# A general path that isn't taken: one skip over it, or three

### Which function is being tuned?

```python
wp = wfts @ ft_w.T + ft_b          # wfts, bfts: 1024 x 5120, nearly all 0, some 1
bp = bfts @ ft_w.T + ft_b          # ft_w: 257 x 5120
w, wpsqt = wp[:, :256], wp[:, 256:]
b, bpsqt = bp[:, :256], bp[:, 256:]
acc = stm * concat([w, b], 1) + (1 - stm) * concat([b, w], 1)
x = crelu(acc)                     # crelu: clip to 0 .. 1
x = crelu(x @ l1_w.T + l1_b)       # 512 -> 32
x = crelu(x @ l2_w.T + l2_b)       # 32 -> 32
x = x @ l3_w.T + l3_b              # 32 -> 1
return x + (wpsqt + bpsqt) * (stm - 0.5)
```

### What does the change do?

TensorE's general path becomes three parts, each behind its own test of the flag's value (which is read once, as before): the products of phase 0, the layers of phase 0, the products of phase 1 with the last waits. The loop over 10 chunks with 24 products in its body becomes a loop over 20 slots with 12 products, in both phases; the load queue and VectorE loop by slots too. The load queue takes the weights from a new array, laid out by slots. The diff, without two hunks that only change an argument list and a semaphore's name:

```diff
@@ -135,7 +135,7 @@
         psq_w = sb("psq_w", [P, KT, PSQ_M], BF16)
         psq_rest = sb("psq_rest", [P, 2, KT], F32)
         psq_bias = sb("psq_bias", [P, 1], F32)
-        psq_slow = sb("psq_slow", [P, KC], F32)
+        psq_slow = sb("psq_slow", [P, KS], F32)
         ones = sb("ones", [P, P], F32)
         pick = sb("pick", [P, HID + 2 * QUARTERS - 1], F32)
         side = sb("side", [P, BATCH], F32)
@@ -433,11 +433,10 @@
                 sp.wait_ge(psq_added, KS * psq_before(SLOTS))
                 sp.wait_ge(lo_ready, NCH)
                 for phase in range(PHASES):
-                    with sp.Fori(0, NCH) as c:
-                        sp.wait_ge(g_chunk_done, c + (NCH * phase + 1))
-                        sp.dma_start(w_raw[:, 0], w[c]).then_inc(g_landed, 16)
-                        for h in range(CH_SLOTS):
-                            sp.dma_start(x_raw[:, h], x[c * CH_SLOTS + (phase * PER + h)]).then_inc(g_landed, 16)
+                    with sp.Fori(0, PER) as s:
+                        sp.wait_ge(g_slot_done, s + (PER * phase + 1))
+                        sp.dma_start(w_raw[:, 0, 0:KS], w_slots[s]).then_inc(g_landed, 16)
+                        sp.dma_start(x_raw[:, 0], x[s + phase * PER]).then_inc(g_landed, 16)
             sp.wait_ge(y_ready[1], 1)
             sp.dma_start(unit_rows(1), y_last[:, :]).then_inc(out_landed[1], 16)
             sp.wait_ge(out_landed[0], 16)
@@ -638,9 +637,9 @@
                             PSQ_BANKS[phase] + i for i in range(BLKS)]:
                         nc.vector.memset(bank[:, b, :], 0.0).then_inc(g_zeroed, 1)
                     nc.vector.memset(psq_acc[:, :, :], 0.0).then_inc(g_zeroed, 1)
-                    with dve.Fori(0, NCH) as c:
-                        dve.wait_ge(g_chunk_done, c + (NCH * phase + 1))
-                        nc.vector.tensor_copy(psq_slow[:, :], con[:, bass.ds(c * KC + C_WP, KC)]).then_inc(g_psq_w_ready, 1)
+                    with dve.Fori(0, PER) as s:
+                        dve.wait_ge(g_slot_done, s + (PER * phase + 1))
+                        nc.vector.tensor_copy(psq_slow[:, :], con[:, bass.ds(s * KS + C_WP, KS)]).then_inc(g_psq_w_ready, 1)
                     dve.wait_ge(g_phase_done, phase + 1)
                     dve.wait_ge(g_zeroed, (2 * MT + BLKS + 1) * (phase + 1))
                     dve_drain(dve, phase, g_drained)
@@ -692,34 +691,33 @@
                                                 start=(first == FIRST_PAIR), stop=(first == LAST_PAIR))
                 done.then_inc(psq_taken, 1)
 
-            def pe_general(pe):
-
-                pe.sem_inc(g_chunk_done, 1)
-                for phase in range(PHASES):
-                    pe.wait_ge(g_zeroed, (2 * MT + BLKS + 1) * (phase + 1))
-                    with pe.Fori(0, NCH) as c:
-                        pe.wait_ge(g_landed, c * (16 * (1 + CH_SLOTS)) + 16 * (1 + CH_SLOTS) * (NCH * phase + 1))
-                        pe.wait_ge(g_psq_w_ready, c + (NCH * phase + 1))
-                        for k in range(KC):
-                            for b in range(BLKS):
-                                moving = x_raw[:, k // KS, k % KS, b * COLS:(b + 1) * COLS]
-                                for m in range(MT):
-                                    nc.tensor.matmul(bank[:, acc_bank(phase, m, b), :], w_raw[:, 0, tile_place(k), m * P:(m + 1) * P],
-                                                     moving, start=False, stop=False, skip_group_check=True)
-                                last = nc.tensor.matmul(bank[0:1, PSQ_BANKS[phase] + b, :], psq_slow[:, k:k + 1],
-                                                        moving, start=False, stop=False, skip_group_check=True)
-                        last.then_inc(g_chunk_done, 1)
-                    pe.wait_ge(g_chunk_done, NCH * (phase + 1) + 1)
-                    pe.sem_inc(g_phase_done, 1)
-                    if phase == 0:
-                        pe.wait_ge(hidden0_ready[2], MT)
-                        pe_psq(pe, 2)
-                        for m in range(MT):
-                            last = pe_l1(pe, m, 0, BLKS, m == 0)
-                        last.then_inc(l1_done[2], 1)
-                        pe_l2(pe, 2)
-                pe.wait_ge(hidden2_ready[2], 1)
-                pe.wait_ge(g_cast_zeroed, SPREAD)
+            def pe_general_phase(pe, phase):
+
+                if phase == 0:
+                    pe.sem_inc(g_slot_done, 1)
+                pe.wait_ge(g_zeroed, (2 * MT + BLKS + 1) * (phase + 1))
+                with pe.Fori(0, PER) as s:
+                    pe.wait_ge(g_landed, s * (2 * 16) + 2 * 16 * (PER * phase + 1))
+                    pe.wait_ge(g_psq_w_ready, s + (PER * phase + 1))
+                    for kk in range(KS):
+                        for b in range(BLKS):
+                            moving = x_raw[:, 0, kk, b * COLS:(b + 1) * COLS]
+                            for m in range(MT):
+                                nc.tensor.matmul(bank[:, acc_bank(phase, m, b), :], w_raw[:, 0, kk, m * P:(m + 1) * P],
+                                                 moving, start=False, stop=False, skip_group_check=True)
+                            last = nc.tensor.matmul(bank[0:1, PSQ_BANKS[phase] + b, :], psq_slow[:, kk:kk + 1],
+                                                    moving, start=False, stop=False, skip_group_check=True)
+                    last.then_inc(g_slot_done, 1)
+                pe.wait_ge(g_slot_done, PER * (phase + 1) + 1)
+                pe.sem_inc(g_phase_done, 1)
+
+            def pe_general_layers(pe):
+                pe.wait_ge(hidden0_ready[2], MT)
+                pe_psq(pe, 2)
+                for m in range(MT):
+                    last = pe_l1(pe, m, 0, BLKS, m == 0)
+                last.then_inc(l1_done[2], 1)
+                pe_l2(pe, 2)
 
             pe.wait_ge(warm_set, 1)
             for _ in range(WARM):
@@ -791,7 +789,13 @@
                         pe.wait_ge(flag_ready, 1)
                         general = pe.value_load(flag[0:1, 0:1], min_val=0, max_val=1)
                         with pe.If(general == 1):
-                            pe_general(pe)
+                            pe_general_phase(pe, 0)
+                        with pe.If(general == 1):
+                            pe_general_layers(pe)
+                        with pe.If(general == 1):
+                            pe_general_phase(pe, 1)
+                            pe.wait_ge(hidden2_ready[2], 1)
+                            pe.wait_ge(g_cast_zeroed, SPREAD)
             pe_l3(pe, 0)
             pe_biases(pe)
             for m in range(MT):
@@ -824,6 +828,7 @@
     x = x.reshape(SLOTS, P, KS, WIDE)
     ft_w = np.asarray(L0_rec_ft_w)
     w = np.ascontiguousarray(feature_blocks(ft_w[0:HALF])[:, :, ::-1])
+    w_slots = np.ascontiguousarray(ft_w[0:HALF].reshape(HALF, PER, KS, P).transpose(1, 3, 2, 0))
     slab = np.concatenate([w[0][:, KC - KS:].reshape(P, -1), x[0][:, 0]], axis=1)
     consts = np.zeros((P, C_ALL), np.float32)
     consts[:, C_FTB:C_FTB + MT] = np.asarray(L0_rec_ft_b)[0:HALF].reshape(MT, P).T
@@ -842,7 +847,7 @@
     consts[:, C_WP:C_ALL] = ft_w[HALF].reshape(KT, P).T
 
     nc = bacc.Bacc("TRN2", target_bir_lowering=False, num_devices=1)
-    arrays = {"slab": slab, "x": x, "w": w, "consts": consts, "stm": np.ascontiguousarray(np.asarray(r_stm).reshape(BATCH))}
+    arrays = {"slab": slab, "x": x, "w": w, "w_slots": w_slots, "consts": consts, "stm": np.ascontiguousarray(np.asarray(r_stm).reshape(BATCH))}
     args = [nc.dram_tensor(name, a.shape, F32, kind="ExternalInput").ap() for name, a in arrays.items()]
     out = nc.dram_tensor("out", (BATCH, 1), F32, kind="ExternalOutput").ap()
     build(nc, *args, out)
```

More of the change, by code:

```diff
@@ L114, with build @@
 PAIRS = pairs_until(SLOTS)
-def build(nc, slab, x, w, consts, stm, out):
+def build(nc, slab, x, w, w_slots, consts, stm, out):
     with ExitStack() as ctx:
@@ L224, in build @@
         g_psq_w_ready = sem("g_psq_w_ready")
-        g_chunk_done = sem("g_chunk_done")
+        g_slot_done = sem("g_slot_done")
         g_phase_done = sem("g_phase_done")
```

### What did one profiled run look like?

One profiled execution on the slowest core, in us unless ns is written; L12 is line 12 of the kernel. 1 busy time (PEld: TensorE's weight loads), 2 busy tenths in 40 slices (PEclk: granted clock), 3 DMA queues, 4 the chain that ended last, 5 costly groups with the idle time before them and its releaser, 6 DMA issues.

```text
span 165.1 us, 2093 instructions
## 1 busy us (share of the span) xinstructions
PE 159.2 (96%) x791; PEld 125.9 (76%) x791; DVE 141.2 (86%) x159; ACT 122.6 (74%) x79; POOL 2.2 (1%) x10
## 2 busy tenths in 40 slices
PE   6799999999999999999999999999999999999993
PEld 2386868888888886888888887888888888787871
DVE  0347697999995599999999999999999999977782
ACT  3148398999889999989999999969785996402110
POOL 5000000000000000000000000000000000000000
PEclk9999999999999999999999999999999999999999
DMA  4999999999999997999999663999888900000000
GB/s 131 299 408 411 410 417 416 427 408 404 427 423 419 415 419 244 387 423 421 415 425 421 272 248 83 413 324 345 359 324 326 385 2 0 2 0 4 4 1 1
DMA packets 8251, 48.12 MB, mean 291 GB/s; under 512 B 936, under 2 KB 1072, under 8 KB 3760
## 3 DMA queue, kind: packets, MB, share of 16 engines
q1 hardware_dynamic: 8152, 47.58, 72.6%
q10 hardware_dynamic: 88, 0.40, 1.0%
HBM read 47.97 MB, written 0.00 MB: 291 GB/s over the span
## 4 chain that ended last, share of the span: by engine, by line
PE 90%; DMA 5%; SPq 2%; DVE 1%; issue 0%
PE bank L676 86%; DMA raw<-x 5%; PE bank L353 2%; PE bank L690 1%; SPq L403 1%; PE bank L362 0%; PE bank L337 0%; DVE x_cast L575 0%; SPq L380 0%; SPq L389 0%; SPq L407 0%; PE bank L344 0%; PE bank L369 0%; PE bank L340 0%; PE bank L373 0%
## 5 line engine op out<-in xcount | busy, mean ns | idle before, releaser
L676 PE MATMUL bank<-x_cast,w_hi 128*128 128x512 f32 x320 | 100.7, 392 | 1.6 <-DVE x_cast L575 1.4
L676 PE MATMUL bank<-x_cast,w_lo 128*128 128x512 f32 x320 | 99.9, 389 | 0.0
L543 DVE SCALAR_TENSOR_TENSOR psq_acc<-raw,con,psq_acc 128x1024 f32<-128x1024 f32 x64 | 78.2, 1277 | 0.2 <-DMA raw<-x 0.2
L469 ACT ACTIVATE low_bits<-raw 128x4096 uint8<-128x4096 uint16 x20 | 72.3, 3616 | 2.0 <-DMA raw<-x 1.8
L676 PEld LDWEIGHTS bank<-x_cast,w_hi 128*128 128x128 f32 x320 | 59.6, 188 | 16.3 <-issue 2.0
L676 PEld LDWEIGHTS bank<-x_cast,w_lo 128*128 128x128 f32 x320 | 60.1, 188 | 12.6
L476 ACT CAST x_cast<-raw 128x2048 fp32r<-128x2048 f32 x19 | 36.3, 1910 | 9.5 <-PE bank L676 7.0
L531 DVE CAST x_cast<-raw 128x2048 fp32r<-128x2048 f32 x16 | 19.5, 1220 | 0.2 <-DMA raw<-x 0.2
L523 DVE TENSOR_TENSOR w_lo<-raw,w_hi 128x1024 fp32r<-128x1024 f32 x9 | 11.0, 1220 | 5.6 <-ACT w_hi L460 5.6
L575 DVE CAST x_cast<-raw 128x1024 fp32r<-128x1024 f32 (+1 forms) x11 | 6.9, 642 | 10.0 <-DMA raw<-slab 6.7
L460 ACT CAST w_hi<-raw 128x1024 fp32r<-128x1024 f32 x9 | 9.4, 1049 | 5.7 <-DMA raw<-w 5.7
(11 more groups left out here) (52 smaller groups left out, 30.4 us busy)
## 6 DMA issues: line engine op xcount, KB each, us to landing
raw<-x SPq DMA_DIRECT2D x35, 1024.0 KB, 7.5
raw<-x SPq DMA_DIRECT2D x9, 512.0 KB, 10.4
raw<-w SPq DMA_DIRECT2D x9, 512.0 KB, 9.5
side<-stm SPq DMA_DIRECT2D x1, 512.0 KB, 11.5
raw<-slab SPq DMA_DIRECT2D x1, 384.0 KB, 4.1
raw<-slab ACTq DMA_DIRECT2D x1, 384.0 KB, 5.9
raw<-w SPq DMA_DIRECT2D x1, 256.0 KB, 6.5
con<-consts SPq DMA_DIRECT2D x1, 249.0 KB, 9.8
```

Of the source, the lines that this page charges most:

```text
L469: nc.scalar.activation(low_bits[:, :, :], words.rearrange("p k (n h) -> p k n h", h=2)[:, :, :, 0], ACT.Copy, accum_out=low_sums[:, pair:p ...
L543: done = nc.vector.scalar_tensor_tensor(acc, x_raw[:, s % RING, kk], weight, acc, ALU.mult, ALU.add)
L676: return nc.tensor.matmul(bank[:, acc_bank(s // PER, m, b), :], (w_hi, w_lo)[part][:, tile_place(k), m * P:(m + 1) * P], x_cast[:, s % CAS ...
```

### How fast was the old version?

| | before |
|---|---|
| median of 3 runs | 167.25 us (167.03 to 167.67) |
| the profiled execution's own time | 166.88 us |
| its span | 165.1 us |
| TensorE busy | 159.2 us, 96% |
| VectorE busy | 141.2 us, 86% |
| ScalarE busy | 122.6 us, 74% |
| DMA queue of kind "instruction", q8 | 7 packets, 0.11 MB |
| chain that ended last, TensorE's share | 90% |

### Did it help?

New time over old: 0.9961, so close to no change.

| | before | after |
|---|---|---|
| median of 20 runs each | 167.41 us (166.5 to 168.11) | 166.59 us (166.12 to 167.3) |
| ratio | | 0.9961, 95% interval 0.9945 to 0.9977 |
| the profiled execution's own time, its span | 166.88, 165.1 us | 166.61, 164.8 us |
| the last 64 products (L676, after L675) | 15.26 us | 14.73 us |

The change makes the kernel faster by 0.39%, that is by 0.65 us (0.39 to 0.92 by the interval); the two medians lie 0.82 us apart. The page of the profile says no more than that TensorE is busy for 97% of the span instead of 96%. The chain of waits shows where: this is the same stretch as the earlier trace rows, in the changed kernel (start, us, what).

The account below looks back on a forecast made before the run. The prediction took TensorE to bound the kernel where the change acts. With the general path not executed, it counted +0.2 us for two further tests, shorter skips perhaps offsetting them, and forecast 167.45 us, range 166.8 to 168.4 us.

Parts of the forecast that it names:

- the break of TensorE at the test: Between the products at 151.52 and 152.14 us on TensorE; reading the flag, testing and skipping were said to cost 0.39 us.
- the sum behind that forecast, +0.2 us: Net change taken for TensorE's skip: two more tests at 0.2 us; shorter skips might give about as much back.
- The saving can't exceed the 0.39 us that show: Cap on the gain at TensorE's test: 0.62 us between products less the usual 0.23 us.
- the floor: Lowest time the prediction allowed the whole kernel, 166.9 us, with all 0.39 us at TensorE's test saved.
- A skip with its test is 0.1 us, two add 0.2 us: Assumed price on TensorE's path of the two further tests of the flag: 0.1 us each, 0.2 us together.
- VectorE's 0.90 us: VectorE's idle time for flag read, test and skip together, used to gauge the price of TensorE's further tests.
- The way to the slower side: Rival: two unhidden tests on TensorE add 1.0 to 1.2 us, ending near 168.4 us; slower by over 0.5% had chance 0.20.
- What is left of the change is how the skip goes: General path isn't executed, so its shorter loop, finer loads and new weight array cost nothing; only TensorE's skipping matters.
- shorter skips may give about as much back: At TensorE's test, jumps over 12, 24 and 12 products instead of 72 might return about 0.2 us.

### Why was the prediction wrong?

The prediction took the break of TensorE at the test for the price of reading a flag, testing it and jumping, said that 0.39 us of it show and that no more could be saved, put 0.2 us on two further tests, and forecast 167.45 us, no change. The kernel became faster by 0.39% (0.23% to 0.55%), to 166.59 us.

A change of under 0.5% had been given 0.76, and 0.39% is one; but the sum behind that forecast, +0.2 us, had the wrong sign, so that much of it was luck.

**The main cause, and the step that failed first: the break is not the price of reading, testing and jumping.** In the kernel before, TensorE waits within the jump for its own code. By its record the one jump took 3.54 us, against 0.37, 0.22 and 0.21 us for the three of the changed kernel. With nothing changed but half of the never executed products left out of the skipped code, the jump took 0.37 us, the 64 products around the test 14.73 us instead of 15.26 us, and the kernel 0.9965 of its time (0.9944 to 0.9985). That is the gain of the whole change. In four kernels with the break, the jump ended 1.46 to 1.51 us after the end of one 16 KB packet of code, and the first product came 0.06 us later; that packet took 0.89 to 1.33 us, and the longer it took, the longer the break, from 0.42 to 0.78 us. And the same long skip, with all of TensorE's later code moved by 80 instructions through tiny products in the warm-up, took 0.37 us and left no break: 14.73 us. So neither the skipped amount nor the test by itself makes the break; what makes it is landing in a packet of code that isn't there yet.

That the jump waits is seen; which packet it lands in is worked out, from instructions counted in the compiled list: packets are about 245 instructions apart, and the skip of before jumps over about 303. From a place late in one packet it passes the whole next one and lands in the one behind it, which is asked for only as the skip crosses; the packet started 0.98 us after the jump had begun. The changed kernel skips about 211, less than a packet, and lands at most in the next one. The long skip moved by 80 starts early in a packet and lands in the next one as well. With the skip split in three and its loops as long as before, the first two jumps took 0.37 and 0.22 us and the third 2.67 us: by the count it is the third that lands in the packet behind the next, which started 1.03 us after the first jump had begun. The Trainium skill, page "Runtime: NRT & Kernel Launch", section "Instruction fetch mechanics", says the same of a taken branch whose target lies outside a window of two 16 KiB pages: the page must be fetched before execution goes on. These runs agree: 2.67 to 3.79 us for the four jumps that ended behind such a packet, 0.37 us at most for the others.

**"The saving can't exceed the 0.39 us that show": too small.** It was read as one interval between two products, 0.62 us, less the usual 0.23 us. But the product behind the break also took 0.34 us to the next instead of 0.23, and a few after it lost a hundredth each. Taken from end to end, the stretch held 15.26 - 14.73 = 0.53 us. That is 0.32% and lies in the measured interval; the measured 0.65 us is 0.12 us more, which that interval doesn't tell from nothing. With the term sized right the floor would have been about 166.7 us and not 166.9 us.

**"A skip with its test is 0.1 us, two add 0.2 us": wrong twice.** A further test has a higher price and none of it shows. The changed kernel with six tests in place of three took 14.73 us for the stretch, as with three or with one, though each further test took 0.2 us by its record. TensorE's sequencer begins the first test 3.2 us before the next product has its turn, and in that time six tests, 1.71 us in all, go by. The wait for code showed because it was longer than that: from the start of the jump to the first product were 3.60 us before, 0.40 us over the 3.20 us of products in flight. That price was also taken to have no row, but the trace of the kernel before records the test and its jump on both engines.

**VectorE's 0.90 us as a measure for TensorE: it doesn't carry over.** The way to the slower side took most of VectorE's idle 0.90 us for test and skip, 0.5 to 0.6 us each, and came to 168.4 us. By the records of the kernel before it is the reading of the flag, 0.55 us, and work on registers, 0.20 us; test and jump took 0.07 us. It stayed 0.90 us with the change, while TensorE's break went from 0.53 us to nothing.

**"What is left of the change is how the skip goes": right.** The weight array, the loads by slots and VectorE's loop had no part that shows, by the run that left them as they were and kept the gain. And "shorter skips may give about as much back" had the sign, but named the wrong part: splitting the path in three with its loops as long as before gave 1.0013 (0.9991 to 1.0035) and a break of 0.42 us. Shorter loops under one test gave 0.9975 (0.9955 to 0.9995).

### What carries over to other kernels?

Code that never runs can still cost time, if skipping it lands the engine in code that has not been loaded. A break marked "issue" at a skip is to be held against the record of the jump on the engine's sequencer, here 3.54 us where others took 0.2 to 0.4 us, and against the engine's instruction packets: if one ends a fixed time ahead of the jump's end, the skip waits for code. Shorter code between test and landing cured it here, while more and shorter jumps didn't. Such a break hangs on where the code lies, so it can come and go with edits far away, and it is to be sized over the whole stretch, not as one gap.

### What did the runs show that wasn't expected?

80 instructions of tiny products in the warm-up, far ahead of the skip, take away a break of 0.53 us near the end, while 16 instructions leave it at 15.51 - 14.73 = 0.78 us and 8 fewer at 0.63 us. Those differences come close to those of the packet's own time, 1.33 and 1.15 us against 1.05 us.

With 6 of 15 wide warm-up products left out, the granted clock of 4 to 14 us was 0.83 on average in two of three profiles (1.00 in the third). The two had left TensorE idle for 1.73 and 0.93 us ahead of the first product that counts, the third for 0.44 us; the kernel before was idle there for 1.21 us and kept 1.00, so idle time alone doesn't tell it. What does was not tried.
